# Two heads of a pair in the two halves of TensorE's rows: logits of a recurrent attention layer

## What was changed

Each head has its own matmuls on its own 64 rows: rows 0 to 63 for one head of the slot, 64 to 127 for the other, into two different banks, issued in turns. `Qmax` and `Qexp` lose their zero halves (8 slots of 128 columns instead of 16 heads). The mask of the diagonal block is added in two parts of 64 columns with a 64-row stationary operand (`spread`). The quadrant that this leaves out is masked by one more row of the stacks: BIG for the first 64 queries, and ones for the keys above 64, so the padding written beside the keys takes another form. The maximum logits of a bank are now those of one half's head of one or more slots, and banks are filled two at a time. The exponential reads each head from its own bank.

```diff
@@ -29,6 +29,9 @@
 K_PARTS = (0, 1, 2, 0, 1, 0)
 Q_PARTS = (0, 0, 0, 1, 1, 2)
 ROWS = len(K_PARTS) * HD
+HALF = P // 2
+EXP_ROWS = ROWS + 3
+DIAG_ROWS = ROWS + 4
 PAD = P // 2 - ROWS
 EPS = 1e-5
 BIG = -2.0 ** 100
...
@@ -966,20 +971,31 @@
             @block.vector
             def _(dve):
                 nc.vector.tensor_copy(identb[:, :], ident[:, :])
-                nc.vector.memset(Qmax[1][:, :, :], 0.0)
+                for i in range(2):
+                    nc.vector.memset(Qmax[i][:, :, :], 0.0).then_inc(cleared, 1)
+                nc.vector.memset(spread[:, :, :], 0.0).then_inc(cleared, 1)
+                nc.vector.tensor_tensor(edge[:, :], ident[:, DIAG_ROWS - 1:DIAG_ROWS], ident[:, HALF + DIAG_ROWS - 1:HALF + DIAG_ROWS],
+                                        ALU.add).then_inc(cleared, 1)
+                dve.wait_ge(cleared, 4)
+                nc.vector.tensor_scalar(edge[:, :], edge[:, :], BIG, None, ALU.mult).then_inc(cleared, 1)
+                for hh in range(2):
+                    r = slice(HALF * hh, HALF * (hh + 1))
+                    for a in range(2):
+                        nc.vector.tensor_copy(spread[r, a, HALF * a:HALF * (a + 1)], ident[r, HALF * hh:HALF * (hh + 1)])
                 dve.wait_ge(c_in, 16)
-                nc.vector.tensor_copy(masks[:, :, :], RT[:, 0, 0:8, :].rearrange("p (a t) q -> p a (t q)", a=2))
-
-            @block.gpsimd
-            def _(pool):
-                nc.gpsimd.memset(Qmax[0][:, :, :], 0.0)
+                for hh in range(2):
+                    r = slice(HALF * hh, HALF * (hh + 1))
+                    nc.vector.tensor_copy(masks[r, :, :], RT[r, 0, 0:8, :].rearrange("p (a t) q -> p a (t q)", a=2)[:, :, HALF * hh:HALF * (hh + 1)])
+                dve.wait_ge(cleared, 5)
+                for i in range(2):
+                    nc.vector.tensor_scalar(Qmax[i][:, :, 0:HALF], Qmax[i][:, :, 0:HALF], edge[:, 0:1], None, ALU.add)
...
@@ -1007,15 +1023,15 @@
     for hh in range(2):
         r = slice(64 * hh, 64 * hh + ROWS)
         if I >= 0:
-            sp.dma_start(Qexp[r, hh::2, :], q_stack[b, hh, :, :, I * P:(I + 1) * P]).then_inc(done, 16)
-            sp.dma_start(Qexp[64 * hh + ROWS:64 * hh + ROWS + 3, hh::2, :],
+            sp.dma_start(Qexp[r, :, :], q_stack[b, hh, :, :, I * P:(I + 1) * P]).then_inc(done, 16)
+            sp.dma_start(Qexp[64 * hh + ROWS:64 * hh + ROWS + 3, :, :],
                          max_dram[b, hh].rearrange("s p q -> p s q")).then_inc(done, 16)
         if I + 1 < LT:
-            sp.dma_start(Qmax[r, hh::2, :], q_stack[b, hh, :, :, (I + 1) * P:(I + 2) * P]).then_inc(done, 16)
+            sp.dma_start(Qmax[r, :, :], q_stack[b, hh, :, :, (I + 1) * P:(I + 2) * P]).then_inc(done, 16)
...
@@ -1046,10 +1062,13 @@
             @block.gpsimd
             def _(pool):
                 for i in range(2):
-                    nc.gpsimd.memset(Qexp[i][:, :, :], 0.0)
+                    nc.gpsimd.memset(Qexp[i][:, :, :], 0.0).then_inc(one_cleared, 1)
+                pool.wait_ge(one_cleared, 2)
+                for i in range(2):
+                    nc.gpsimd.tensor_scalar(Qexp[i][:, :, 0:HALF], Qexp[i][:, :, 0:HALF], edge[:, 0:1], None, ALU.add)
                 nc.gpsimd.memset(Apos[:, :], 1.0)
                 nc.gpsimd.memset(one[:, :], 0.0).then_inc(one_cleared, 1)
-                pool.wait_ge(one_cleared, 1)
+                pool.wait_ge(one_cleared, 3)
                 nc.gpsimd.memset(one[:, HD:HD + 1], 1.0)
                 send_rest(pool)
 
@@ -1089,28 +1108,38 @@
                 if n >= n_big:
                     pe.wait_ge(exp_done, n - n_big + 1)
                 for J in range(I + 1):
-                    out = big[n % n_big][:, J * 2 * P:(J + 1) * 2 * P]
-                    last = nc.tensor.matmul(out, Kst[b % 2][:, s, J * P:(J + 1) * P], Qexp[b % 2][:, 2 * s:2 * s + 2, :],
-                                            start=True, stop=(J < I), skip_group_check=True)
-                last = nc.tensor.matmul(out, identb[:, :], masks[:, 1:2, :].broadcast_to([P, 2, P]), start=False,
-                                        stop=True, skip_group_check=True)
+                    for hh in range(2):
+                        r = slice(HALF * hh, HALF * hh + (DIAG_ROWS if J == I else EXP_ROWS))
+                        nc.tensor.matmul(big[n % n_big][:, hh * L + J * P:hh * L + (J + 1) * P], Kst[b % 2][r, s, J * P:(J + 1) * P],
+                                         Qexp[b % 2][r, s, :], start=True, stop=(J < I), skip_group_check=True)
+                for a in range(2):
+                    for hh in range(2):
+                        r = slice(HALF * hh, HALF * (hh + 1))
+                        c0 = hh * L + I * P + a * HALF
+                        last = nc.tensor.matmul(big[n % n_big][:, c0:c0 + HALF], spread[r, a, :], masks[r, 1, :], start=False,
+                                                stop=(a == 1), skip_group_check=True)
                 last.then_inc(exp_mm, 1)
 
-            def max_logits(b, n):
-                m = b * n_max + n
-                out = max_banks[m % 3]
-                if m >= 3:
-                    pe.wait_ge(max_done, m - 2)
-
-                diagonal = out[:, 0:per_bank * keys_ahead].rearrange("p (h t) -> p h t", h=per_bank)[:, :, keys_now:keys_ahead]
-                nc.tensor.matmul(diagonal, identb[:, :], masks[:, 0:1, :].broadcast_to([P, per_bank, P]), start=True,
-                                 stop=False, skip_group_check=True)
+            def max_logits(b, w):
+                m = b * n_max + 2 * w
                 for j in range(per_bank):
-                    h = n * per_bank + j
-                    last = nc.tensor.matmul(out[:, j * keys_ahead:(j + 1) * keys_ahead], Qmax[b % 2][:, h, :],
-                                            Kst[b % 2][:, h // 2, 0:keys_ahead], start=False, stop=(j == per_bank - 1),
-                                            skip_group_check=True)
-                last.then_inc(max_mm, 1)
+                    s = w * per_bank + j
+                    for k0, k1 in ((0, keys_now), (keys_now, keys_ahead)):
+                        for hh in range(2 if k1 else 0):
+                            if k0 == 0 and j == 0 and m + hh >= 3:
+                                pe.wait_ge(max_done, m + hh - 2)
+                            r = slice(HALF * hh, HALF * hh + (DIAG_ROWS if k1 == keys_ahead else EXP_ROWS))
+                            nc.tensor.matmul(max_banks[(m + hh) % 3][:, j * keys_ahead + k0:j * keys_ahead + k1], Qmax[b % 2][r, s, :],
+                                             Kst[b % 2][r, s, k0:k1], start=(k0 == 0 and j == 0), stop=False, skip_group_check=True)
+                for a in range(2):
+                    for hh in range(2):
+                        r = slice(HALF * hh, HALF * (hh + 1))
+                        heads = max_banks[(m + hh) % 3][:, 0:per_bank * keys_ahead].rearrange("p (j t) -> p j t", j=per_bank)
+                        last = nc.tensor.matmul(heads[:, :, keys_now + a * HALF:keys_now + (a + 1) * HALF], spread[r, a, :],
+                                                masks[r, 0:1, :].broadcast_to([HALF, per_bank, HALF]), start=False, stop=(a == 1),
+                                                skip_group_check=True)
+                        if a:
+                            last.then_inc(max_mm, 1)
 
             def sums(b, u):
                 n = b * NSLOT + 2 * u
...
@@ -1160,13 +1189,13 @@
             for n in range(B * NSLOT if now else 0):
                 b, s = divmod(n, NSLOT)
                 act.wait_ge(exp_mm, n + 1)
+                logits = big[n % n_big][:, :].rearrange("p (h k) -> p h k", h=2)
                 if I:
                     if n >= 4:
                         act.wait_ge(sum_mm, n // 2 - 1)
-                    nc.scalar.activation(Eoff[:, n % 4, 0:I, :, :].rearrange("p j h q -> p (j h q)"),
-                                         big[n % n_big][:, 0:I * 2 * P], ACT.Exp, scale=scale)
+                    nc.scalar.activation(Eoff[:, n % 4, :, 0:keys_now - P], logits[:, :, 0:keys_now - P], ACT.Exp, scale=scale)
                 nc.scalar.activation(Ed[:, :, :].rearrange("p (g t) q -> p g t q", g=4)[:, 2 * (n % 2):2 * (n % 2) + 2, n // 2, :],
-                                     big[n % n_big][:, I * 2 * P:(I + 1) * 2 * P].rearrange("p (j q) -> p j q", j=2),
+                                     logits[:, :, keys_now - P:keys_now],
                                      ACT.Exp, scale=scale).then_inc(exp_done, 1)
 
         @block.vector
@@ -1174,16 +1203,12 @@
             for b in range(B):
                 if ahead:
 
-                    cols = mx[:, 0, b * NH:(b + 1) * NH].rearrange("p (j s) -> p s j", j=2)
                     for n in range(n_max):
                         m = b * n_max + n
                         dve.wait_ge(max_mm, m + 1)
-                        h = n * per_bank
```

(42 more changed lines are left out.)

## The computation

```python
logits = jnp.einsum('bhqd,bhkd->bhqk', q, k) * scale          # scale = 8 ** -0.5
causal_mask = jnp.triu(jnp.full((s, s), -jnp.inf, dtype=logits.dtype), 1)
probs = jax.nn.softmax(logits + causal_mask, axis=-1)
L = jnp.eye(s, dtype=probs.dtype) - jnp.tril(probs, -1)
rhs = jnp.diagonal(probs, axis1=-2, axis2=-1)[..., None] * v
A = jax.scipy.linalg.solve_triangular(L, rhs, lower=True)
```

## The kernel as it stood

| what | value |
|---|---|
| median of 3 runs | 1323.97 us (1321.8 to 1327.36) |
| profiled execution, its own time | 1321.72 us |
| span of the profile | 1319.9 us |
| TensorE busy, matmuls / weight loads | 975.0 us (74%) / 766.7 us |
| VectorE busy | 875.7 us (66%) |
| ScalarE busy | 465.2 us (35%) |
| GpSimd busy | 347.5 us (26%) |
| L1186, reductions of maximum logits, x352 | 203.4 us |
| L1093, exp logits, x640 | 115.4 us |
| L1110, maximum logits, x491 | 117.7 us |
| L1106, masks of the maximum logits, x352 | 91.1 us |

### Its profile

The page is one execution under the profiler, slowest core; times in us unless marked ns, Lnnn a source line. Parts: engine busy times, 40 slices in busy tenths (PEclk is TensorE's granted clock), DMA queues, the critical chain, the costliest instruction groups (busy, mean ns, idle before and its releaser), DMA issues. The chain is left out here.

```text
span 1319.9 us, 24117 instructions
## 1 busy us (share of the span) xinstructions
PE 975.0 (74%) x8437; PEld 766.7 (58%) x8458; DVE 875.7 (66%) x2703; ACT 465.2 (35%) x1066; POOL 347.5 (26%) x410
## 2 busy tenths in 40 slices
PE   5377399993247406696888978788997898988854
PEld 5166299992232104465775557675666776767754
DVE  6655273221968806598987879977888983039867
ACT  2233144442423300241224532225552126952125
POOL 1177255552006617002140002230002131002231
PEclk9998599997558857796788987788997678987777
DMA  9399388863403886541203520303431213521118
GB/s 213 54 186 261 98 245 242 232 206 93 117 26 83 248 242 148 127 123 34 70 29 92 131 67 24 102 24 107 121 90 48 68 35 102 152 73 41 29 37 235
DMA packets 241800, 153.60 MB, mean 116 GB/s; under 512 B 80432, under 2 KB 226096, under 8 KB 241424
## 3 DMA queue, kind: packets, MB, share of 16 engines
q1 hardware_dynamic: 232528, 133.04, 39.2%
q0 software_dynamic: 9152, 19.02, 4.4%
HBM read 96.76 MB, written 55.24 MB: 115 GB/s over the span
## 5 line engine op out<-in xcount | busy, mean ns | idle before, releaser
L1186 DVE TENSOR_REDUCE mx<-banks 128x1 f32<-128x384 f32 (+3 forms) x352 | 203.4, 635 | 59.6 <-PE banks L1110 51.4
L1166 ACT ACTIVATE Eoff<-banks 128x256 f32<-128x256 f32 (+2 forms) x192 | 114.9, 599 | 86.8 <-PE banks L1095 77.7
L800 POOL DMA_INDIRECT o_dram<-step_o,step_to x80 | 85.7, 1071 | 212.0 <-ACT step_o L789 199.8
L1168 ACT ACTIVATE Ed<-banks 128x256 f32<-128x256 f32 x256 | 97.9, 382 | 111.3 <-PE banks L1095 111.3
L1106 PE MATMUL banks<-masks,identb 128*128 128x128 bf16 (+2 forms) x352 | 91.1, 259 | 61.2 <-DMA Qmax<-q_stack 50.2
L1093 PE MATMUL banks<-Qexp,Kst_Pn 128*128 128x256 bf16 x640 | 115.4, 282 | 22.5 <-DMA Qmax<-q_stack 11.3
L1402 DVE TENSOR_TENSOR prod<-A,Kst_Pn 128x80 f32<-128x80 f32 (+15 forms) x512 | 129.9, 297 | 0.6
L1409 DVE TENSOR_REDUCE A<-prod 128x8 f32<-128x80 f32 (+15 forms) x512 | 126.9, 291 | 0.0
L1308 POOL TENSOR_TENSOR A<-A,Kst_Pn 128x256 f32<-128x256 f32 x16 | 14.5, 908 | 412.1 <-DVE Kst_Pn L1343 412.1
L1110 PE MATMUL banks<-Kst_Pn,Qmax 128*128 128x128 bf16 (+3 forms) x491 | 117.7, 312 | 0.0
L756 PE MATMUL banks<-step_xT,step_w 128*128 128x256 f32 x320 | 101.6, 473 | 2.1 <-issue 1.5
(11 more groups left out here) (205 smaller groups left out, 1864.0 us busy)
## 6 DMA issues: line engine op xcount, KB each, us to landing
Kst_Pn<-k_stack SPq DMA_DIRECT2D x32, 512.0 KB, 4.4
rows_dram<-blank SPq DMA_DIRECT2D x12, 858.0 KB, 11.5
e_w<-in_L_w1T_dram SPq DMA_DIRECT2D x39, 256.0 KB, 3.0
e_w<-in_L_w2T_dram SPq DMA_DIRECT2D x39, 256.0 KB, 3.6
Qmax<-q_stack SPq DMA_DIRECT2D x64, 96.0 KB
Qexp<-q_stack SPq DMA_DIRECT2D x64, 96.0 KB
Kst_Pn<-k_stack SPq DMA_DIRECT2D x16, 384.0 KB, 4.1
step_xt<-rows_dram SPq DMA_DIRECT2D x40, 132.0 KB, 2.3
```

What stands on the lines that cost most here:

```text
L800: self.nc.gpsimd.indirect_dma_start(self.o_dram, bass.IndirectOffsetOnAxis(self.to[n][:, j:j + 1], 0), self.o[n][:, j, :], None).then_inc( ...
L1166: nc.scalar.activation(Eoff[:, n % 4, 0:I, :, :].rearrange("p j h q -> p (j h q)"), big[n % n_big][:, 0:I * 2 * P], ACT.Exp, scale=scale)
L1168: nc.scalar.activation(Ed[:, :, :].rearrange("p (g t) q -> p g t q", g=4)[:, 2 * (n % 2):2 * (n % 2) + 2, n // 2, :], big[n % n_big][:, I ...
L1186: nc.vector.tensor_reduce(out, logits, AX_X, ALU.max, negate=True).then_inc(max_done, 1)
```

## Timing with the edit

Slower: a run takes 1.8% more time than it did.

The changed kernel took 1348.3 us, median of 4 runs (1341.8 to 1379.4), beside 1322.88 us before: a ratio of 1.0176, 95% interval 1.0151 to 1.0202; the ratio leaves out the slow execution of 1379.4 us. It is slower by about 25 us; 1306 us had been predicted. The profiled execution took 1348.45 us, its span is 1345.9 us, 26.0 us more than before.

The account below looks back on a forecast made before the run. In blocks 1 and 2 neither TensorE nor VectorE alone was at its limit, three banks passing between them; in block 3 TensorE was busy throughout. Gains of 6, 6, 5 and 2 less 1 us setup: 18 off 1324, 1306 us, range 1288 to 1325.

Parts of the forecast that it names:

- The step that failed: Logit stages: two 64-row matmuls stream together, giving half of the streaming back in exp and max parts, less short-instruction costs.
- three block terms: Logit stages of blocks 1, 2 and 3, 64 slots each: gains of 6, 6 and 5 us.
- The way to slower that the prediction named: Weight loads unhidden, 54 ns a pair; hand-over adds 0.1 us a slot in three stages: 19 us, 1343 us; slower 0.17.
- Block 1, from 1.25 to 1.15 us a slot, 6 us gained: Logit stage of block 1, 64 slots: a slot falls from 1.25 to about 1.15 us, gaining 6 us.
- Block 2, from 1.54 to 1.45 us, 6 us gained: Logit stage of block 2, 64 slots: a slot falls from 1.54 to about 1.45 us, gaining 6 us.
- Block 3, 5 us gained: Logit stage of block 3, without reductions, 64 slots: a slot falls from 1.08 to about 1.0 us, gaining 5 us.
- Block 0, 2 us gained: Logit stage of block 0: perhaps 2 us gained.
- Setup, 1 us lost: Setup for the change: costs 1 us.

Follow-up runs that it names:

- the exponential part alone: Changed kernel with only the exponential logits in row halves; maximum logits, their masks, Qmax and reductions as in the kernel before: 1324.45 us, ratio 1.0003.
- the maximum part alone: Changed kernel with only the maximum logits in row halves; exponential logits, their masks, Qexp and ScalarE instructions as in the kernel before: 1332.09 us, ratio 1.0061.

## Review

### Why the prediction was wrong

The kernel was to take 1306 us and took 1348.3. **The main cause is TensorE's clock in block 1**, the stage of logits from 704.7 to 814.9 us: it runs at a granted clock of 0.50 from end to end, the 1.2 GHz level, where it had 0.97 before, and takes 110.2 us instead of 84.4. That 25.8 us is as large as the whole difference of 25 us; elsewhere 12.8 us of losses (11.0 outside of the four stages, 1.8 in block 2) and 12.6 of gains (blocks 0 and 3) cancel.

**The step that failed** is the one under every term of the sum: that streaming half as much leaves TensorE free at the speed it had. The prediction took its three block terms from stretches at clock 1.00 and never asked whether a stream with half of the array's work in it would still be granted that clock. In block 1 it wasn't. That this is what cost the time was shown, not only argued. Useless matmuls of 128 rows added to every slot of block 1 brought the kernel from 1348.3 to 1325.6 us. With useless 64-row matmuls four executions took 1320.2 to 1359.4 us, and the one of 1320.2 us had its block 1 at 0.97 and done in 86.9 us. Giving the stage full clock at its first slot didn't help: it was at 0.50 again 17 us into the stage, and the execution took 1350.5 us.

What the clock hangs on was tried in the kernel before, with block 1 thinned to as many columns as the change leaves. The stage took 75.0 us at 0.93 on all 128 rows, 96.2 us at 0.50 on 64 of them with the same instructions, and 74.7 us at 0.95 with each matmul cut into two 64-row halves side by side. So neither few columns nor halves side by side lose the clock by themselves; few columns on half of the rows do. The run on 64 rows also leaves out some products that aren't zero. These alone can't be the measure: from the logits the change takes out only products with zeros, and the clock fell all the same. The Trainium skill, "TensorE: Matmul & The Clock Gate", Part 1, What's actually happening, says that the default is the throttled state and that activity releases it. By that rule an idler engine can be a slower one; the traces agree, with 96.2 us against 75.0 us for the same instructions, columns and waits.

**The way to slower that the prediction named** was another one, 1343 us: weight loads that don't hide behind short matmuls, at 54 ns for a load and its matmul, and 0.1 us more a slot for the hand-over of two banks. The time came near it by luck, as the mechanism isn't what the traces show. At full clock the eight 51-row loads of a slot of block 3 took 0.24 us together, 30 ns for each on average. The hand-over didn't lengthen the slots where the clock was full: 1.48 us in block 2 (1.55 before), and 1.21 us in the eight slots that block 1 ran at full clock when it was given at the door (1.25 before). The Trainium skill, the same page, Part 3, The mechanism, says that a weight load overlaps running matmuls only where their row groups differ. Here neighbouring matmuls use different halves, and the 0.24 us fit that; the "only" isn't borne out: in block 3 of the kernel before, where loads and matmuls all use the same 128 rows, loads are shown busy 15.5 us and matmuls 20.0 us of the same 20 us.

Term by term:

- Block 1, from 1.25 to 1.15 us a slot, 6 us gained: at the clock it got a slot took 1.69 us, and 25.8 us were lost. The term was too large at full clock as well: the only eight slots that show it took 1.21 us each, which over 64 slots is an estimate of 2 us.
- Block 2, from 1.54 to 1.45 us, 6 us gained: near it where the clock was full (eight slots in 11.81 us, 1.48 each; before in 12.42, 1.55), which would be 5 us; but the stage's mean clock was 0.85, and it took 106.3 us for 104.5.
- Block 3, 5 us gained: 6.5, as reasoned. ScalarE is the limit now, with one slot every 0.97 us.
- Block 0, 2 us gained: 6.1, too small.
- Setup, 1 us lost: this was mis-sized, 8.1 us up to block 0's first matmul. 3.3 us of it come, by the timeline, from the new `affine_select` of 3.82 us in the first stage: one small VectorE instruction beside it ended only when it did (3.40 us for 0.17). A GpSimd pass over `Qexp` of 3.12 us, for halved clears that save 1.7, puts another 1.4 us ahead of GpSimd's sends, the last work of block -1. The rest wasn't taken apart.

**Why half of the change wasn't enough either.** With the exponential part alone the kernel took 1324.45 us and with the maximum part alone 1332.09, both at full clock in block 1. Each then alternates 64-row and 128-row matmuls, and at every change from 128 rows to 64 the weight loads wait about 0.2 us: 13.7 us in block 1 with the maximum part alone, where the stage took 3.2 us longer than before.

**Open.** The thinned stream with both halves side by side held full clock and the changed kernel's didn't. So what in the changed stream tips the clock isn't shown. The two differ in the rows that products use (51 or 52 of 64), in 64-column masks, and in the hand-over of two banks; which of these does it wasn't tried. Nor was the change without the `affine_select`. A kernel with full clock in all stages wasn't run; from the terms above, an estimate is 1348 less 28 us for block 1 (25.8 back and 2 gained) and less 7 us for block 2 (64 slots at 1.48 instead of 1.55 us, from 104.5): about 1314 us.

### What to carry to other kernels

Before work is taken off TensorE in a stage where it is the busy engine, read the granted clock there and ask whether what is left still earns it: a sum worked out at 1.00 may be played at 0.50, and then half the work can cost more than the whole did (110.2 us for 84.4 in block 1). Packing in row halves paid where the clock held, as in block 3 here (0.96, 6.5 us gained). Where another engine is nearly the limit, as VectorE in block 1 (busy 16.8 of 20 us before), it has little to gain and the clock to lose. Setup that goes to an idle engine isn't free: look at which instructions of its neighbours stretch beside it.

### What the runs showed of the hardware

- At equal columns, instructions and waits the rows in use decide the granted clock: 0.93 on 128 rows, 0.50 on 64. With each matmul cut into two of 64 rows side by side, twice the instructions, it is 0.95.
- A granted clock isn't kept: with full clock at its start block 1 fell to 0.50 at 723 us with TensorE's records busy for 13.86 of the 16.5 us before. And a busy engine isn't always lifted: block 1 of the changed kernel stayed at 0.50 with TensorE shown busy 18.1 of 20 us, and the thinned stage on 64 rows with 19.4 of 20.
- Near that edge one kernel has several times: the changed kernel with filler in block 1 took 1320 to 1359 us in four executions.
- Where 64-row matmuls followed those of 128 rows, the weight loads waited 0.2 us, as they do at the change to and from 32 output columns; the change from 64 rows to 128 shows no such wait.
- A VectorE `tensor_scalar` on 128 x 4 elements that takes 0.17 us took 3.40 us beside a GpSimd `affine_select` on 16 x 4096 elements of bf16, and both ended at the same time; the four `bn_aggr` just ahead of it took their usual 0.38 us beside the same select.
